# A routed MoE stage in which two of each group's eight row loads are issued by ScalarE

## The diff under test

From the fourth group on (q = 3 and later), SyncE issues the loads of a group's first three tiles (six transfers), and ScalarE those of the fourth tile (two transfers), after the silu of group q - 2 and ahead of its eviction of hT. ScalarE reads the row numbers itself, two registers at a time, for two groups at once, and waits for the same two signals as SyncE. Both halves count on the same semaphore.

```diff
+        act_row_register = [SCL.alloc_register(f"act_row{n}") for n in range(4)]
...
-                        for i in range(4):
+                        for i in range(3 if q > 2 else 4):
                             for h in range(2):
                                 row = SP.snap(...)
                                 SP.dma_start(tile[q % 3][...], sorted_rows[bass.ds(row, ROWS), :])...
...
+                    row_at = {}
+
+                    def load_last_rows(q):
+
+                        if q % 2 == 0 or q == 3:
+                            first = q - q % 2
+                            for h in range(2):
+                                SCL.load(act_row_register[2 * h:2 * h + 2], table[0:1, 1, h, 4 * first + 3:4 * first + 8:4])
+                                for n in range(2):
+                                    row_at[first + n, h] = SCL.snap(act_row_register[2 * h + n], min_val=0, max_val=NE * T - ROWS)
+                        SCL.wait_ge(*quad(tT_mm, q - 3))
+                        SCL.wait_ge(*goal_ready(q - 2))
+                        for h in range(2):
+                            SCL.dma_start(tile[q % 3][ROWS * h:ROWS * h + ROWS, 3, :],
+                                          sorted_rows[bass.ds(row_at[q, h], ROWS), :]).then_inc(*tile_loaded[q % 3].inc)
...
                     silu(1)
                     evict_hT(1)
+                    load_last_rows(3)
                     for n in range(2, QUADS):
                         if n + 1 < QUADS:
                             odd_weights(n + 1)
                         silu(n)
+                        if n + 2 < QUADS:
+                            load_last_rows(n + 2)
                         evict_hT(n)
```

## The program it belongs to

```python
x = x + 0.5 * _L0_ffn_ref(_layernorm(x), ...)      # 8 experts, dense
x = x + _L0_attn_ref(_layernorm(x), ...)
x = x + 0.5 * _L0_ffn_ref(_layernorm(x), ...)
x = x + 0.5 * _L1_ffn_ref(_layernorm(x), ...)      # sparse, 32 experts, top 4
x = x + _L1_attn_ref(_layernorm(x), ...)
x = x + 0.5 * _L1_ffn_ref(_layernorm(x), ...)      # sparse again

def _L1_ffn_ref(x, router_w, router_bias, gate_w, up_w, down_w, ...):
    scores = softmax(flat @ router_w.T + router_bias)
    topk_scores, topk_idx = top_k(scores, 4)       # normalised to sum 1
    h = silu(einsum('nd,ehd->neh', flat, gate_w)) * einsum('nd,ehd->neh', flat, up_w)
    expert_out = einsum('neh,edh->ned', h, down_w)
    sel = take_along_axis(expert_out, topk_idx)
    out = (sel * topk_scores).sum(axis=1)
    return out + silu(flat @ sgate_w.T) * (flat @ sup_w.T) @ sdown_w.T
```

## Baseline

| | us |
|---|---|
| median of 3 runs | 930.18 (929.4 to 931.34) |
| profiled execution, own time | 929.86 |
| its span, first to last instruction | 927.4 |
| PE busy | 756.1 |
| DVE busy | 558.7 |
| POOL busy | 426.6 |
| ACT busy | 412.2 |

### Its profile

One profiled execution on the slowest core, in us unless ns is written; L12 is line 12 of the kernel. 1 busy time (PEld: TensorE's weight loads), 2 busy tenths in 40 slices (PEclk: granted clock), 3 DMA queues, 4 the chain that ended last, 5 costly groups with the idle time before them and its releaser, 6 DMA issues.

```text
span 927.4 us, 19352 instructions
## 1 busy us (share of the span) xinstructions
PE 756.1 (82%) x6670; PEld 579.0 (62%) x6670; DVE 558.7 (60%) x1668; ACT 412.2 (44%) x1007; POOL 426.6 (46%) x437
## 2 busy tenths in 40 slices
PE   7889988989999998888996767776888997677750
PEld 6778755589877866777774544443666774444530
DVE  6975677568767678966762334443876653434434
ACT  4657655646245445455323344440554232444420
POOL 4645510026100036366671465665357771646660
PEclk9989999999999989899999899997998997999985
DMA  8999999800000081011111333325011112333326
GB/s 226 220 219 218 220 224 221 184 4 4 3 1 1 1 292 49 1 51 42 44 60 49 105 94 87 92 73 203 2 36 54 54 58 59 87 82 92 90 64 235
DMA packets 118527, 90.43 MB, mean 98 GB/s; under 512 B 12064, under 2 KB 109728, under 8 KB 118432
## 3 DMA queue, kind: packets, MB, share of 16 engines
q1 hardware_dynamic: 107200, 68.90, 31.6%
q0 software_dynamic: 9216, 19.68, 6.2%
q10 hardware_dynamic: 2016, 0.63, 0.3%
HBM read 31.76 MB, written 57.41 MB: 96 GB/s over the span
## 4 chain that ended last, share of the span: by engine, by line
PE 36%; SPq 21%; DVE 15%; issue 11%; POOL 10%; DMA 3%; ACT 3%; DVEq 0%; POOLq 0%; ACTq 0%
SPq L710 17%; POOL sorted_rows L452 7%; PE banks L1844 5%; PE banks L1302 4%; PE banks L1857 3%; PE banks L1903 3%; POOL expert_rows L728 2%; SPq L695 2%; PE banks L401 2%; PE banks L402 2%; PE banks L403 2%; PE banks L176 2%; DVE hT L1215 2%; SPq L709 1%; PE banks L1892 1%
## 5 line engine op out<-in xcount | busy, mean ns | idle before, releaser
L728 POOL DMA_INDIRECT expert_rows<-y,goal x160 | 153.1, 957 | 135.8 <-DVE y L832 62.6
L452 POOL DMA_INDIRECT sorted_rows<-rows_x,row_of x128 | 126.1, 985 | 66.3 <-issue 37.2
L1174 ACT ACTIVATE ys<-banks,wtab 128x128 f32<-128x128 f32 x256 | 73.1, 370 | 63.9 <-PE banks L1302 52.4
L894 PE MATMUL banks<-routed_w,t 128*64 x320 | 89.4, 426 | 7.6 <-DVE t L801 4.5
L894 PE MATMUL banks<-routed_scratch,t 128*64 128x256 f32 x320 | 89.5, 426 | 0.0
L401 PE MATMUL banks<-x_high,w_high 128*128 128x512 f32 x192 | 85.6, 446 | 0.4 <-POOL w_low L1053 0.4
L801 DVE COPY t<-banks 128x512 f32<-128x512 f32 x38 | 26.2, 691 | 94.4 <-PE banks L872 82.4
L1302 PE MATMUL banks<-w,hT 128*128 128x128 f32 x512 | 73.5, 289 | 11.7 <-DVE hT L1215 11.5
L1302 PEld LDWEIGHTS banks<-w,hT 128*128 128x128 f32 x512 | 67.0, 198 | 21.5 <-DVE hT L1215 19.1
L1100 POOL TENSOR_TENSOR x<-ys,x 128x512 f32<-128x512 f32 x43 | 54.9, 1277 | 53.8 <-ACT ys L1174 53.5
L208 POOL TENSOR_TENSOR rstd<-rstd,mhalf 128x4 f32<-128x4 f32 x24 | 25.5, 1064 | 117.0 <-DVE rstd L202 116.7
(11 more groups left out here) (313 smaller groups left out, 1838.9 us busy)
## 6 DMA issues: line engine op xcount, KB each, us to landing
sorted_rows<-zeros SPq DMA_DIRECT2D x32, 1120.0 KB, 16.8
tile<-sorted_rows SPq DMA_DIRECT2D x320, 35.0 KB, 2.0
routed_w<-in_ffn_w SPq DMA_DIRECT2D x8, 768.0 KB, 11.9
w<-in_ffn_w SPq DMA_DIRECT2D x20, 192.0 KB, 3.5
expert_rows<-y,goal POOLq DMA_INDIRECT x160, 2.3
sorted_rows<-rows_x,row_of POOLq DMA_INDIRECT x128
xnT<-expert_rows SPq DMA_DIRECT2D x2, 1024.0 KB, 5.7
r_home<-expert_rows SPq DMA_DIRECT2D x2, 1024.0 KB, 8.0
```

The costliest lines, as they stand in the source:

```text
L452: POOL.indirect_dma_start(sorted_rows, bass.IndirectOffsetOnAxis(self.row_of[:, g, i:i + 1], 0), rows_x[:, 4 * g + i // TOPK, :], None).th ...
L728: POOL.indirect_dma_start(expert_rows, bass.IndirectOffsetOnAxis(goal[:, 4 * q + i:4 * q + i + 1], 0), y[q % 6][:, i * P:(i + 1) * P], Non ...
L894: last = PE.matmul(pairs(q)[ROWS * h:ROWS * h + ROWS, i, :], t[q % 2][:, rows], weights(q, i, h, slice(0, 2 * P)), start=True, stop=True)
L1174: last = SCL.mul(ys[s % 2][:, j * P:(j + 1) * P], bank[4 + s % 2][:, j * P:(j + 1) * P], wtab[:, t, e:e + 1])
```

## On the chip

The edit saved 3.8% of the run time.

| | before | after |
|---|---|---|
| median of ten runs, us | 933.14 (929.4 to 936.82) | 898.14 (893.74 to 907.34) |
| ratio, 95% interval | | 0.9623 (0.9589 to 0.9656) |
| profiled execution, own time, us | 929.86 | 902.4 |
| its span, us | 927.4 | 899.6 |

The changed kernel is 3.8% faster, by 35.0 us of the medians taken side by side. It shows less than the medians because the profiled execution before was one of its kernel's short ones (929.86 us, where the ten go from 929.4 to 936.82) and the one after one of the long ones (902.4 us, where they go from 893.74 to 907.34).

The account below looks back on a forecast made before the run. SyncE's issuing was taken to bound the kernel; moving two loads would bring a group to 5.3 to 5.4 us, 0.7 to 0.8 us times 34 groups, about 26 us less: 904 us, range 893 to 919 us (8 in 10).

Parts of the forecast that it names:

- What bounded the kernel: SyncE's issuing in the sparse layers: loads every 0.66 us, eight make 5.3 us, about 6.1 us a group with register loads and waits.
- The time of a group after the change: In the two sparse layers, 5.3 to 5.4 us a group, 0.7 to 0.8 us less for each of 34 groups.
- GpSimd's floor of 5.05 us for four stores: GpSimd's stores follow every 1.26 us, 5.05 us a group whatever the loads do; gain at most 40 us in all.
- That allowance: TensorE, ScalarE and GpSimd, all near 5 us, wait on one another: 5.3 to 5.4 us a group rather than 5.05.
- The starting point: A group before the change takes about 6.1 us on SyncE: eight loads, register loads and a wait now and then.
- The next limits: After SyncE drops to about 4.6 us a group, TensorE, ScalarE and GpSimd would all be near 5 us.
- the estimate that two issues bring ScalarE to about 5 us a group: On ScalarE, two issues with register reads cost 1.3 us, table reads half a microsecond; busy roughly 5 us a group.
- the way to the other side: ScalarE issues only after its silu, delaying hT's eviction: 6.2 us a group, about 934 us; slower by over 0.2%: chance 0.08.

## Afterwards

### Why the prediction was right, and which term was mis-sized

**What bounded the kernel: right.** Predicted were 904 us with 893 to 919 us around it, and 898.14 us were measured. The prediction put the stage down to SyncE's issuing, eight loads at 0.66 us. In the profile before, SyncE's load line held 66.6% of the chain of waits from 508 to 584 us; after the change it holds 3.3%. The main cause of the 35.0 us gain (933.14 to 898.14 us, ratio 0.9623, 0.9589 to 0.9656) is that two of eight issues left SyncE's serial program. It is the number of issues, not the bytes or the queue: cutting one of SyncE's loads into two of half the rows cost 19.6 us (930.08 to 949.64 us), and moving only one load to ScalarE gained 17.9 us (930.08 to 912.17 us), about half of the whole, with SyncE's load line still at 65.8% of the chain. Landings did not get quicker: in both kernels a load that SyncE issues lands 2.0 us after its issue (median). The Trainium skill (DMA: Bandwidth & Descriptors, section "Issuing engines are not separate DMA queues") says the same, that issuing from several engines saves only the sequencer's time; it adds that this time is usually small relative to the DMA. Here 0.66 us against 2.0 us of landing was the whole bound, since landings overlap and issues do not. TensorE's granted clock rose with the change (0.93 to 1.00 from 530 to 600 us), but no line of TensorE stands in the chain before, so a faster TensorE alone would not have shortened a group; this is read from the chain and not tried.

**The time of a group after the change: the term that was mis-sized.** The prediction reckoned with 6.1 us a group before and 5.3 to 5.4 us after, which is GpSimd's floor of 5.05 us for four stores and 0.25 to 0.35 us for engines that wait on each other; a gain of 0.7 to 0.8 us times 34 groups made its 26 us. That allowance did not come. The weighting of group 3 to that of group 17, in VectorE's timeline of the first layer, takes in the kernel before and then in the changed one:

```profile
530.95 0.69 DVE L832 TENSOR_TENSOR y<-banks,part 128x512 f32<-128x512 f32 x1
...
617.99 0.68 DVE L832 TENSOR_TENSOR y<-banks,part 128x512 f32<-128x512 f32 x1
```

```profile
531.84 0.68 DVE L852 TENSOR_TENSOR y<-banks,part 128x512 f32<-128x512 f32 x1
...
602.48 0.68 DVE L852 TENSOR_TENSOR y<-banks,part 128x512 f32<-128x512 f32 x1
```

That is 87.04 us and 70.64 us for fourteen groups, 6.22 us and 5.05 us a group; in the second layer of the changed kernel it is 4.99 us. The starting point was low as well: the 106.3 us for 17 groups that the prediction read from GpSimd's stores make 6.25 us a group and not 6.1. So a group gained 1.17 us and not 0.7 to 0.8 us. From the first store of group 3 on GpSimd's stores follow almost without a break: 85.9 us to the last in each layer, where there had been 100.9 and 103.3 us. That the sum came out nearer than its terms is in part luck: 1.17 us times 34 would be 40 us, but the last two groups of a layer take some 3.95 and 2.7 us in both kernels and gain nothing, GpSimd's last stores come 1.4 and 2.2 us later behind them, and the start-up loses time. The traced pair has 30.6 us for the two stages and 27.8 us for the span; the medians' 35.0 us are broken down by no trace.

**A loss that was not foreseen.** From the first store of group 0 to the first of group 2 the time grew from 16.4 to 17.0 us in the first layer and from 12.9 to 18.3 us in the second. Of these 6.0 us, 3.8 us lie between the first stores of groups 1 and 2, in the second layer before and then after the change:

```profile
788.81 0.95 POOL L728 DMA_INDIRECT expert_rows<-y,goal  x1 [2.34 <-DVE y L832]
...
794.65 0.96 POOL L728 DMA_INDIRECT expert_rows<-y,goal  x1 [1.11 <-DVE y L832]
```

```profile
777.24 0.96 POOL L729 DMA_INDIRECT expert_rows<-y,goal  x1 [4.94 <-DVE y L852]
...
785.85 0.96 POOL L729 DMA_INDIRECT expert_rows<-y,goal  x1 [3.85 <-DVE y L852]
```

The chain of waits of the changed kernel there (start us, us; L774 evicts hT, L783 reads row numbers, L789 issues loads, L892 are TensorE's transposes of a group):

```profile
774.59 0.49 ACT hT L774
775.18 0.48 ACTq L783
...
775.95 0.49 ACTq L789
776.62 1.97 DMA tile<-sorted_rows
778.63 0.66 PE banks L892 x4
```

Group 3's last loads wait in ScalarE's program behind the eviction of group 1's hT, and TensorE's program stands at group 3's transposes until they land, ahead of the down weights of group 2. Between the first stores of groups 1 and 2 the three traces with two loads moved take 6.6 to 9.1 us, the three with none 5.6 to 6.1 us; with one load moved it is 5.9 and 6.2 us, with three 8.1 and 10.0 us. So the loss grows with the loads that are moved; the cause was read from the traces and not tried by itself. The other 2.2 us lie ahead of group 1's first store, before ScalarE's loads come into play, and stay open. With the 6.0 us the traced pair adds up: 32.4 us won from the first store of group 3 on (100.93 + 103.29 less 85.89 + 85.90), 4.1 us between the first stores of groups 2 and 3, 6.0 us lost ahead of them, 30.6 us in all; 2.9 us went before the stage, where its first store came at 509.76 us instead of 506.82 us, and the spans differ by 27.8 us. These 2.9 us are not put down to the change: over the eight traces of old and new kernels the first store comes at 506.2 to 517.1 us, in no order of theirs.

**The next limits: half right.** The prediction named TensorE, ScalarE and GpSimd as close together near 5 us. Leaving out a quarter of GpSimd's stores in the second layer left the other engines at 4.99 us a group with and without, and took 5.8 us off the wait for the last stores (890.65 us, not separable from the changed kernel by time). Moving a third load to ScalarE took 24.5 us back (901.38 to 925.87 us on one chip) and made a group 5.64 us. That fits the estimate that two issues bring ScalarE to about 5 us a group; and the way to the other side that the prediction feared, in which ScalarE's issues hold its own next steps up until a group takes 6.2 us, begins one load later. That way took it that the issues come only after the silu ahead of them; in the trace an issue can begin before that silu does (545.48 us against 545.80 us). Which engine of the loop sets the 4.99 us with two loads moved stays open: its chain is spread over TensorE, ScalarE and VectorE.

### What to carry to other kernels

Where a chain of waits is one engine's transfer issues at a constant distance, count issues, not bytes, and move them to an engine that has a wait in its program long enough to hold them; here two loads, 1.3 us, fitted a 3.25 us wait, and a third did not pay. Look for the next engine's cost of the same unit of work, and take it as the new time unless a row shows a wait between the engines. Check the first units apart: an in-order engine that takes over early loads can make the start-up longer, as the traces here suggest.

### What the runs showed of the hardware

A load with a row number from a register took SyncE 0.47 us to issue for 64 rows (median), and 0.44 us and 0.32 us for the two 32-row halves of a load cut in two; from one issue to the next it is 0.66 us, and 1.19 us for both halves. On ScalarE the same issue took 0.49 us (median of 68). It can run beside ScalarE's own arithmetic: in the changed kernel an issue began at 545.48 us while copies that had begun at 544.56 us ran on to 545.89 us. The loads that SyncE issues landed 2.0 us after their issue (median) with two queues as with one, and one of ScalarE's 1.97 us after. TensorE's granted clock in the stretch from 530 to 600 us rose from 0.93 to 1.00 of full speed where TensorE was busy for 58.2 us instead of 51.1 us of the 70; over both layers gate and up went from 426 to 403 ns a matmul. The kernel with one load cut in two, whose groups are longer and whose TensorE was busy for 47.6 us there, had 0.90.
